# A windowed attention that turns its output earlier in a step, and key scaling moved from VectorE to ScalarE and GpSimd

## The diff under test

In the band phase TensorE's `turn_out(i - 3)` goes from the end of step i to its head. In the query-key-value phase `scale_k` leaves VectorE: ScalarE scales heads 0 to 3 with one activation for each head (`scale_low`), GpSimd heads 4 to 7 with one product (`scale_high`). The rotated tile has three buffers in place of two, and turning and copying out come one step later (lag 5 for 4).

```diff
@@ a_band_phase, tensor
             for i in range(NT + 3):
+                if 3 <= i:
+                    turn_out(i - 3)
                 if 1 <= i <= NT:
                     turn(i - 1, 2)
                     turn(i - 1, 3)
...
                 if 1 <= i <= NT:
                     weigh(i - 1)
-                if 3 <= i:
-                    turn_out(i - 3)
@@ f_qkv_phase
-        rot = m.sb("rot", [P, 2, 2 * F_INNER])
+        rot = m.sb("rot", [P, 3, 2 * F_INNER])
@@ gpsimd
+            def scale_high(t, s):
+                wait(pool, k.rn_done, t + 1, base)
+                wait(pool, k.rot_done, t + 1, base)
+                wait(pool, k.turned, t - 1, base)
+                pool.tensor_tensor(kn[:, s, CUT:].rearrange("p (h d) -> p h d", d=F_HD),
+                                   rot[:, t % 3, F_INNER + CUT:].rearrange("p (h d) -> p h d", d=F_HD),
+                                   bc(g.rn[:, t, F_HEADS + LOW:], 2, F_HD), ALU.mult).then_inc(k.k_high, 1)
-            pipeline(pool, NT, [(norms, 3), (tables, 1)], tail=NT)
+            pipeline(pool, NT, [(norms, 3), (scale_high, 3), (tables, 1)], tail=NT)
@@ tensor
-                pe.wait_ge(k.k_scaled, t + 1 + base)
+                pe.wait_ge(k.k_low, t + 1 + base)
+                pe.wait_ge(k.k_high, t + 1 + base)
-            pipeline(pe, NT, [(turn_y, 1), (project, 2), (turn_qk, 4)], tail=NT)
+            pipeline(pe, NT, [(turn_y, 1), (project, 2), (turn_qk, 5)], tail=NT)
@@ scalar
+            def scale_low(t, s):
+                act.wait_ge(k.rn_done, t + 1 + base)
+                act.wait_ge(k.rot_done, t + 1 + base)
+                wait(act, k.turned, t - 1, base)
+                for h in range(LOW):
+                    cut = slice(h * F_HD, (h + 1) * F_HD)
+                    last = act.activation(kn[:, s, cut], rot[:, t % 3, F_INNER + h * F_HD:F_INNER + (h + 1) * F_HD],
+                                          ACT.Identity, bias=g.zcol[:, 0:1],
+                                          scale=g.rn[:, t, F_HEADS + h:F_HEADS + h + 1])
+                last.then_inc(k.k_low, 1)
-            pipeline(act, NT, [(take_y, 1), (take_qkv, 2), (keep, 4)], tail=NT)
+            pipeline(act, NT, [(take_y, 1), (take_qkv, 2), (scale_low, 4), (keep, 5)], tail=NT)
@@ vector
-                wait(dve, k.turned, t - 1, base)
-                dve.tensor_tensor(rot[:, s, :], part_c[:], part_s[:], ALU.add).then_inc(k.rot_done, 1)
+                wait(dve, k.turned, t - 2, base)
+                dve.tensor_tensor(rot[:, t % 3, :], part_c[:], part_s[:], ALU.add).then_inc(k.rot_done, 1)
-            def scale_k(t, s):
-                dve.wait_ge(k.rn_done, t + 1 + base)
-                dve.wait_ge(k.rot_done, t + 1 + base)
-                wait(dve, k.turned, t - 1, base)
-                dve.tensor_tensor(kn[:, s, :].rearrange("p (h d) -> p h d", h=F_HEADS),
-                                  rot[:, s, F_INNER:].rearrange("p (h d) -> p h d", h=F_HEADS),
-                                  bc(g.rn[:, t, F_HEADS:], 2, F_HD), ALU.mult).then_inc(k.k_scaled, 1)
-            pipeline(dve, NT, [(sums, 2), (rotate, 2), (scale_k, 3)], tail=NT)
+            pipeline(dve, NT, [(sums, 2), (rotate, 2)], tail=NT)
```

More of the change, by code:

```diff
@@ L834, in __init__ @@
         self.rn_done = sem("rn_done")
-        self.k_scaled = sem("k_scaled")
+        self.k_low = sem("k_low")
+        self.k_high = sem("k_high")
         self.turned = sem("turned")
@@ L897, in f_qkv_phase @@
         H2 = F_HD // 2
+        LOW = F_HEADS // 2
+        CUT = LOW * F_HD
         @block.sync
@@ L942, in turn_qk @@
                 for j in range(4):
-                    pe.transpose(psR[:, 0, j * P:(j + 1) * P], rot[:, s, j * P:(j + 1) * P], g.ident[:])
-                pe.wait_ge(k.k_scaled, t + 1 + base)
+                    pe.transpose(psR[:, 0, j * P:(j + 1) * P], rot[:, t % 3, j * P:(j + 1) * P], g.ident[:])
+                pe.wait_ge(k.k_low, t + 1 + base)
+                pe.wait_ge(k.k_high, t + 1 + base)
                 wait(pe, k.k_kept, t, base)
```

## The computation

```
x = attention_a(x)   # linear attention, and attention in a window of 64 tokens: 16 heads of 8
x = ffn(x)           # 2 layers
x = attention_b(x)   # full attention, 16 heads of 64 in 4 groups
x = ffn(x)           # 2 layers

# one layer of ffn
qkv = shift_token(x) @ wqkv                 # 8 heads of 64
q, k = l2norm(q) * qs, l2norm(k) * ksc      # each head's row over its norm
q, k = rotary_xpos(q, k)                    # q*cos*scale + rotate_half(q)*sin*scale; k with 1/scale
x = x + local_attention(q, k, v) @ wo
x = x + mlp(layernorm(shift_token(x)))
```

## Baseline

| | us |
|---|---|
| time, median of 3 runs (lowest, highest) | 2679.17 (2678.75, 2681.18) |
| the profiled execution: time, span of the profile | 2680.15, 2678.3 |
| busy in the span: PE, DVE, ACT, POOL | 2291.2, 1927.2, 1678.4, 1485.7 |
| band phase, 110 to 240 us: busy PE, DVE, ACT, POOL | 92.97, 74.58, 74.04, 0.00 |
| the same stretch: granted TensorE clock | 0.77 of full |
| first layer's query-key-value phase, 350 to 412 us: busy PE, DVE, ACT, POOL | 46.33, 61.62, 33.38, 42.50 |
| the same stretch: granted TensorE clock | 0.92 of full |
| DVE busy in the four 100 us stretches that hold these phases (from 325, 572, 2176 and 2424 us) | 92.02, 91.94, 91.93, 91.69 |

### Its profile

The page is one execution under the profiler, slowest core; times in us unless marked ns, Lnnn a source line. Parts: engine busy times, 40 slices in busy tenths (PEclk is TensorE's granted clock), DMA queues, the critical chain, the costliest instruction groups (busy, mean ns, idle before and its releaser), DMA issues. The chain is left out here.

```text
span 2678.3 us, 48960 instructions
## 1 busy us (share of the span) xinstructions
PE 2291.2 (86%) x18264; PEld 1230.5 (46%) x18264; DVE 1927.2 (72%) x2616; ACT 1678.4 (63%) x3473; POOL 1485.7 (55%) x866
## 2 busy tenths in 40 slices
PE   3676477886986899999999999999999946987697
PEld 1454236753773333333333333333333323874486
DVE  6655796579555687788777787778878469558755
ACT  3554156754872477777777677777777734874595
POOL 3000261046011498989998998899999956015402
PEclk9777688998896799999999999999999968998898
DMA  2100001100200000000000000000000010200111
GB/s 77 42 4 2 27 0 44 36 14 1 57 24 22 1 1 1 1 1 1 1 1 1 1 1 1 1 1 1 1 1 1 1 27 1 61 19 14 22 44 31
DMA packets 37698, 39.12 MB, mean 15 GB/s; under 512 B 14724, under 2 KB 26136, under 8 KB 37464
## 3 DMA queue, kind: packets, MB, share of 16 engines
q1 hardware_dynamic: 37464, 35.98, 5.5%
HBM read 15.52 MB, written 1.05 MB: 6 GB/s over the span
## 5 line engine op out<-in xcount | busy, mean ns | idle before, releaser
L1519 POOL TENSOR_TENSOR bh_acc<-bh_acc,bh_pt 128x1024 f32<-128x1024 f32 x448 | 1058.4, 2363 | 107.3 <-ACT bh_pt L1754 51.5
L1656 DVE TENSOR_REDUCE bh_mx<-bh_psM 128x2 f32<-128x1024 f32 x512 | 622.1, 1215 | 251.9 <-PE bh_psM L1552 251.9
L1754 ACT ACTIVATE bh_pt<-bh_psS 128x1024 f32<-128x1024 f32 x512 | 496.7, 1022 | 275.9 <-PE bh_psS L1567 275.1
L1579 PE MATMUL bh_psO<-bh_pt,bh_v 128*64 128x512 f32 x2048 | 495.8, 605 | 0.0
L1567 PE MATMUL bh_psS<-bh_qT,bh_kT 64*128 64x512 f32 x2048 | 484.2, 592 | 1.4 <-ACT bh_psS L1742 1.4
L1742 ACT COPY bh_psS<-bh_row 128x1024 f32<-128x1024 f32 x321 | 325.0, 1031 | 0.0
L1552 PE MATMUL bh_psM<-bh_kr,bh_qr 64*128 64x512 f32 x1024 | 269.4, 520 | 19.1 <-DVE bh_mx L1656 15.1
L1567 PEld LDWEIGHTS bh_psS<-bh_qT,bh_kT 64*128 64x128 f32 x2048 | 193.8, 186 | 142.3 <-issue 95.8
L1689 DVE COPY bh_psS<-bh_row 128x1024 f32<-128x1024 f32 x191 | 232.7, 1218 | 30.1 <-ACT bh_pt L1754 30.0
L1552 PEld LDWEIGHTS bh_psM<-bh_kr,bh_qr 64*128 64x128 f32 x1024 | 105.5, 187 | 306.3 <-issue 301.8
L1579 PEld LDWEIGHTS bh_psO<-bh_pt,bh_v 128*64 128x64 f32 x2048 | 124.4, 136 | 221.1 <-issue 202.8
(11 more groups left out here) (463 smaller groups left out, 4520.3 us busy)
## 6 DMA issues: line engine op xcount, KB each, us to landing
f_wqkv<-in_wqkv SPq DMA_DIRECT2D x6, 768.0 KB, 4.2
f00b_vs<-f_V SPq DMA_DIRECT2D x32, 128.0 KB, 2.3
f01b_vs<-f_V SPq DMA_DIRECT2D x32, 128.0 KB, 2.3
f10b_vs<-f_V SPq DMA_DIRECT2D x32, 128.0 KB, 2.3
f11b_vs<-f_V SPq DMA_DIRECT2D x32, 128.0 KB, 2.3
g_tab<-in_tables SPq DMA_DIRECT2D x1, 2048.0 KB, 10.0
f_w<-in_w SPq DMA_DIRECT2D x4, 341.0 KB
a_v<-a_v SPq DMA_DIRECT2D x8, 144.0 KB, 2.8
```

Source lines behind the costliest of these rows:

```text
L1519: pool.tensor_tensor(acc[:, j % 2], acc[:, j % 2], pt[:, n % RING], ALU.add).then_inc(k.summed, 1)
L1579: last = pe.matmul(psO[half[h], :], v[:, kt, gr * B_HD:(gr + 1) * B_HD], pt[:, n % RING, h, :], start=kt == 0, stop=kt == KEYS - 1)
L1656: dve.tensor_reduce(mx[:, j % 2, q, :, c], psM[:], axis=AX.X, op=ALU.max).then_inc(k.topped, 1)
L1754: act.activation(pt[:, n % RING], psS[:, 2 * (n % 2):2 * (n % 2) + 2, :], ACT.Exp).then_inc(k.exped, 1)
```

## Timing with the edit

Change in run time: -3.1%.

The changed kernel takes 2597.23 us (median of 4 runs, 2591.72 to 2597.30) against 2678.96 us (4 runs, 2675.95 to 2681.18): a ratio of 0.9691, 95% interval 0.9674 to 0.9707, 82 us less. The profiled execution took 2597.18 us, its span is 2595.3 us (before 2678.3).

The account below looks back on a forecast made before the run. VectorE was taken to bound the query-key-value phases, with GpSimd next; in the band phase TensorE waits for ScalarE's exponentials, which wait for the turned output. 2679.2 - 40 - 25 = 2614 us, range 2590 to 2645.

Parts of the forecast that it names:

- VectorE bounds the query-key-value phases: Query-key-value phases: VectorE busy 61.62 of 62 us, TensorE and GpSimd wait for it; about 5.8 us a step.
- GpSimd as the next bound: Query-key-value phases: GpSimd's 2.92 + 0.85 + 0.25 us a tile plus 0.85 for the new product, 4.9 us; step 5.0 to 5.1.
- 40 us: Four query-key-value phases: about 0.75 us saved over 14 steady steps each, less about 1 us at a phase's end.
- The 1 us that the end of each phase was to cost: End of each query-key-value phase: scaling takes longer there, costing about 1 us of the saving.
- the 1.21 us of a key scaling: Query-key-value phases: key scaling takes 1.21 of VectorE's about 5.8 us a step, which the change takes off.
- The forecast that VectorE would need 4.7 us: Query-key-value phases: without the key scaling VectorE would need some 4.7 us a step.
- The strongest slower way: Query-key-value phases: SBUF contention adds 1.2 us each to GpSimd's new product and the rotation; about 2694 us; slower overall 0.04.
- ScalarE's four activations: Query-key-value phases: four small activations add an estimated 1.1 us to ScalarE's about 3.1 us a step.
- The band phase, 25 us: Band phase: TensorE's 2.14 us wait for the exponentials goes; 1.8 us counted over 14 steps, some 25 us.
- ScalarE simply run ahead: Band phase: with the turn at the step's head, its input is long ready and ScalarE runs ahead; the 2.14 us go.
- The step read in one place (10.4 us): Band phase: a step was taken as 10.4 us in the profile before the change.
- the clock at its 0.77: Band phase: the granted clock was left as it is, at 0.77.

## Afterwards

### Why the prediction was right, and where it was not

**The outcome and its main cause.** The change took 82 us off (2678.96 to 2597.23 us). 60 of them come from the key scaling, which left VectorE, the engine that bounds the query-key-value phases: with it alone moved to ScalarE and GpSimd (with the third buffer and the later turning that belong to the move) the kernel took 2618.86 us. The rest comes from the turn of the output, for which ScalarE no longer stands still ahead of work that TensorE needs: with it alone moved to the head of the step, 2655.01 us.

**VectorE bounds the query-key-value phases, and what is taken off it is gained: right.** It was busy for 61.62 of 62 us before, and for 59.55 of 60 after. The mean step from rotation to rotation was (417.0 - 330.8) / 15 = 5.75 us before and (378.3 - 307.6) / 15 = 4.71 after.

**GpSimd as the next bound, 4.9 us a tile and so a step of 5.0 to 5.1: mis-sized.** The step came to 4.71 us and VectorE stayed the bound. This is the term that made 40 us of what measured 60. The prediction took the table product at its 0.85 us and gave the new product of the same size as much. But those 0.85 us held waiting: undisturbed the table product takes 0.73 us, and the new one 0.61. GpSimd then needs 2.92 + 0.73 + 0.61 + 0.25 = 4.51 us and 0.19 us of waiting for the rotation, and keeps up with VectorE's 4.71. The 1 us that the end of each phase was to cost did not come either: from the last rotation to the last copy of the keys it is 384.1 - 378.3 = 5.8 us, before 6.2.

**What the 1.21 us of a key scaling were.** The prediction read them as work. They were 0.68 us of work and 0.53 of waiting for GpSimd. The trace of the kernel before has both lengths, 1.21 us for 13 of a phase's 16 scalings, beside the table product, and 0.68 for the last three, where GpSimd has none left to make:

```profile
357.11 2.92 POOL L918 TENSOR_TENSOR f_rn<-f00q_ssc,g_mhalf 128x16 f32<-128x16 f32 x1
...
359.05 1.23 DVE L1000 TENSOR_TENSOR f00q_rot<-f00q_part_c,f00q_part_s 128x1024 f32<-128x1024 f32 x1
360.01 0.86 POOL L911 TENSOR_TENSOR f00q_tabw<-g_tab,f_sc 128x256 f32<-128x256 f32 x1
360.19 1.22 DVE L1006 TENSOR_TENSOR f00q_kn<-f00q_rot,f_rn 128x512 f32<-128x512 f32 x1
...
412.82 0.69 DVE L1006 TENSOR_TENSOR f00q_kn<-f00q_rot,f_rn 128x512 f32<-128x512 f32 x1
```

The proof is a run: with one wait added to the kernel before, which kept GpSimd's table product from starting until the scaling was done, the scaling took 0.68 us and the kernel 2652.08 us, 26.5 us less. So the clash is worth some 26 of the 60 us. The forecast that VectorE would need 4.7 us came out all the same, since the change takes work and waiting off together. After it GpSimd's products run beside VectorE's sums (1.214 us, before 1.205) and its first product of the rotation, which reads PSUM (1.216 us, before 1.207); neither is held up. SBUF — State Buffer, section "SBUF: two separate sides", of the Trainium skill says that VectorE with two SBUF inputs and a GpSimd operation that reads SBUF take a shared port pair in turn, each for its whole instruction. The trace agrees for the products of 128x256, and not for GpSimd's power of 128x16: it runs from 357.11 to 360.03 us in the lines above, beside the first microsecond of the rotation, and neither is longer for it (2.92 and 1.23 us). So a GpSimd operation that reads SBUF does not always keep VectorE out to its end.

**The strongest slower way, GpSimd and VectorE in each other's way over SBUF: a true mechanism on the wrong side.** It gave 2694 us, for 1.2 us more on GpSimd's new product and on the rotation. The clash was already in the kernel before, and the change removed it, because the operation that moved was the one that clashed. Of VectorE's work there only the sum that ends the rotation still reads two SBUF tensors, and it took 1.225 us before and 1.226 after.

**ScalarE's four activations, an estimated 1.1 us: too low, and harmless.** They took 1.44 us a tile, and ScalarE is busy for 55.56 of 60 us. ScalarE: Activation LUTs, section "Rules for kernel authors", of the Trainium skill gives about 0.3 us for an activation and 0.83 ns an element; by this page four of 64 elements are an estimated 1.4 us, and the trace agrees.

**The band phase, 25 us: right in its cause, and near in its sum partly by luck.** The turn alone measured 23.9 us. ScalarE stood still for 58.2 us in all at the copy of the turned output, ahead of the exponentials that TensorE needed next. That is the cause: moving ScalarE's copy to a later place, with TensorE's order untouched, gave 20.2 us by itself at nearly the same granted clock (0.77 over the phase for 0.74). ScalarE still waited 35.4 us at the copy there, but TensorE's wait for ScalarE fell from 28.0 to 12.9 us. Nor does ScalarE simply run ahead after the change, as was forecast. Its waits (us in total, times, longest) in the kernel before, 93 to 250 us, and then in the kernel after, 93 to 227 us:

```profile
ACT a_winT L602 <- PE aw_psW L514: 58.2, 16, 5.6
...
ACT aw_pts L597 <- PE aw_psT L494: 7.8, 14, 2.1
```

```profile
ACT aw_pts L597 <- PE aw_psT L494: 38.4, 23, 5.4
...
ACT a_winT L602 <- PE aw_psW L514: 4.4, 2, 3.8
```

Of the 53.8 us that went at the copy, 30.6 came back as waiting for the turned probabilities; 23.2 are left, the phase's gain. The step read in one place (10.4 us) was a long one; from first to last bias sum the mean was (230.7 - 90.7) / 15.5 = 9.0 us, after it (211.8 - 90.2) / 15.5 = 7.8. TensorE's idle time in the phase did not fall by what it had waited for ScalarE, 28.0 us, but from 157 - 111.24 = 45.8 to 134 - 97.20 = 36.8, by 9. The other 14 us are busy time: the same matmuls took 97.20 us for 111.24, as the granted clock over the phase went from 0.74 to 0.86. The prediction had left the clock at its 0.77: a miss, and new holes in TensorE's stream made up for it, so that the 25 us expected from idle time alone met 9 us less idle and 14 us of shorter matmuls. These waits of TensorE in the kernel after (us in total, times, longest) stand in the band phase, 93 to 227 us:

```profile
PE aw_psO L506 <- issue: 16.4, 14, 2.3
PE aw_psS L485 <- issue: 12.7, 11, 1.5
...
PE aw_psT L494 <- issue: 3.1, 2, 1.7
```

and these in the kernel before, 93 to 250 us:

```profile
PE aw_psT L494 <- ACT aw_pts L597: 25.8, 13, 2.0
PE aw_psO L506 <- issue: 8.7, 9, 1.9
PE aw_psS L485 <- issue: 4.4, 4, 2.0
```

Waits for ScalarE are replaced in part by "issue", time in which TensorE waits for nothing that the profile shows: 32.2 us for 13.1.

**Left open.** Why the clock rose, and what the issue holes are, was not tried; the clock goes with the order, as in 110 to 220 us it was 0.88 and 0.90 in the two kernels with the turn at the head, and 0.77 and 0.75 in the two with it at the end. Nor were the third buffer and the later turning of queries and keys taken apart from the scaling: the 60 us are theirs together.

### What to carry to other kernels

Before a duration in a profile is taken as an operation's cost, look for the same operation at a place where the neighbouring engine is idle: the last three key scalings of a phase took 0.68 us while the other 13 took 1.21, and that showed in the kernel before. Where VectorE reads two SBUF tensors and GpSimd makes a product of two more, give GpSimd's its place beside VectorE's reductions or its PSUM operations, if need be by a wait. And do not end an engine's step with a wait for the end of another engine's step, when work that the other needs next is queued behind it: here that cost 20 to 24 us.

### What the runs showed of the hardware

- A product of two SBUF tensors on VectorE and one on GpSimd take turns in whole instructions. GpSimd's product of 128x256 took 1.76 us when it was started with a rotation (1.22 us, two SBUF inputs), 0.85 when it was started 0.3 us ahead of the rotation's end, and 0.73 alone. The one that stood waiting went ahead of VectorE's next instruction, which then was 1.21 us long instead of 0.68.
- GpSimd's power of only 128x16, 2.92 us in every other place, took 3.89 us when it was started 0.1 us after the start of a rotation (1.22 us): it waits at its start as a product does. But once under way it does not hold VectorE up. A key scaling beside it took 0.70 us, and in every step before and after the change it runs beside the rotation for about 1 us, with both at their usual 2.92 and 1.23 us.
- In the band phase TensorE was busy for 7.15 of 10 us both before (110 to 240 us) and after (110 to 220 us), and the granted clock was 0.77 and 0.90, a mixture of its levels 1.2 and 2.4 GHz.
- Streams of 128 small matmuls (32x96 and 96x9) show holes of up to 2.3 us in their middle, most of them over 0.7 us, that no semaphore explains.
